# The last round of an expert stage by products, and the order of the weight loads

**Trace summary.** How to read it: one execution, slowest core, us unless ns; L and a number is a source line. 1 busy time by engine, 2 the same in 40 slices (tenths; PEclk the granted TensorE clock), 3 DMA queues, 4 the chain that set the end, 5 groups by cost and what they waited for, 6 DMA issues and landing times.

```text
span 2397.2 us, 57448 instructions
## 1 busy us (share of the span) xinstructions
PE 2179.2 (91%) x22468; PEld 1910.7 (80%) x22468; DVE 1343.5 (56%) x3312; ACT 1008.4 (42%) x2149; POOL 1151.6 (48%) x911
## 2 busy tenths in 40 slices
PE   6749999999999995999899999729999999999997
PEld 6739988899999995777777777628998899999997
DVE  7745544455555552578777786645554455555552
ACT  4433433344444342445545564424443343444442
POOL 4754667654444433214343333244676654444443
PEclk9999999999999997999899999859999999999999
DMA  8522344454444434102211121222433444343442
GB/s 331 201 91 49 80 99 80 98 111 79 99 80 97 92 62 125 43 4 73 73 39 56 56 73 41 86 75 66 98 81 78 99 107 86 92 100 82 100 80 29
DMA packets 129223, 209.41 MB, mean 87 GB/s; under 512 B 24876, under 2 KB 105328, under 8 KB 122864
## 3 DMA queue, kind: packets, MB, share of 16 engines
q0 software_dynamic: 57344, 69.21, 17.6%
q1 hardware_dynamic: 71696, 137.62, 16.7%
HBM read 136.03 MB, written 72.88 MB: 87 GB/s over the span
## 4 chain that ended last, share of the span: by engine, by line
PE 39%; issue 6%; POOL 5%; DVE 4%; DMA 3%; another core or an unknown queue 2%; ACT 1%; POOLq 0%; SPq 0%; DVEq 0%; ACTq 0%
PE bank L637 10%; PE bank L648 10%; PE bank L721 9%; PE bank L809 3%; POOL out_rows L447 2%; POOL slot_table L381 2%; DMA out_rows<-yb,tab 2%; PE bank L842 2%; PE bank L777 1%; PE bank L792 1%; PE bank L881 1%; PE bank L626 1%; PE bank L827 1%; DMA tab<-slot_table 1%
## 5 line engine op out<-in xcount | busy, mean ns | idle before, releaser
L1103 ACT ACTIVATE h<-bank 128x512 f32<-128x512 f32 x512 | 305.6, 597 | 797.5 <-PE bank L637 720.2
L648 PE MATMUL bank<-w2h,hh 128*128 128x256 f32 x2048 | 583.1, 285 | 0.0
L1670 DVE CAST hh<-h 128x512 fp32r<-128x512 f32 x512 | 224.7, 439 | 638.4 <-ACT h L1103 598.6
L648 PE MATMUL bank<-w2h,hl 128*128 128x256 f32 x2048 | 580.5, 283 | 0.0
L648 PE MATMUL bank<-w2l,hh 128*128 128x256 f32 x2048 | 580.4, 283 | 0.0
L428 POOL DMA_INDIRECT xe<-xn_rows,tab x256 | 277.0, 1082 | 343.6 <-issue 214.8
L637 PE MATMUL bank<-xh,w1h 128*128 128x512 f32 x1024 | 408.9, 399 | 18.5 <-ACT h L1103 14.0
L648 PEld LDWEIGHTS bank<-w2h,hh 128*128 128x128 f32 x2048 | 391.9, 191 | 19.1
L637 PE MATMUL bank<-xl,w1h 128*128 128x512 f32 x1024 | 406.6, 397 | 0.0
L648 PEld LDWEIGHTS bank<-w2l,hh 128*128 128x128 f32 x2048 | 392.4, 192 | 17.1
L637 PE MATMUL bank<-xh,w1l 128*128 128x512 f32 x1024 | 400.7, 391 | 0.0
(11 more groups left out here) (209 smaller groups left out, 3270.4 us busy)
## 6 DMA issues: line engine op xcount, KB each, us to landing
stg<-in_L_ffn_w SPq DMA_DIRECT2D x64, 1024.0 KB
xb<-acc SPq DMA_DIRECT2D x9, 1024.0 KB, 8.3
xa<-in_L_attn_x SPq DMA_DIRECT2D x8, 1024.0 KB, 14.3
xn_rows<-xa SPq DMA_DIRECT2D x8, 1024.0 KB
xn_rows<-xn_r SPq DMA_DIRECT2D x8, 1024.0 KB, 5.2
xr<-acc SPq DMA_DIRECT2D x7, 1024.0 KB, 4.9
out_rows<-xr SPq DMA_DIRECT2D x7, 1024.0 KB
slot_table<-pay,idx POOLq DMA_INDIRECT x256
```

Source lines behind the costliest of these rows:

```text
L648: last = pe.matmul(o, a[:, fj, s], c[:, fj, :], start=(fj == 0 and n == 0 and t % 2 == 0), stop=(fj == FJ - 1 and n == 2), skip_group_chec ...
L1103: act.activation(h32[fj % 2][:], bank[fj % 2][:], ACT.Gelu_apprx_tanh).then_inc(f.gelu, 1)
L1670: dve.tensor_copy(hh[:, fj, :], h32[fj % 2][:]).then_inc(f.hh, 1)
```

**Timings so far.**

| what | value |
|---|---|
| time, median of 3 runs | 2401.9 us (2401.65 to 2407.89) |
| profiled execution, its own time | 2399.01 us |
| its span in the profile | 2397.2 us |
| granted TensorE clock over the span | 0.967 of full |
| TensorE busy, matmuls | 2179.2 us (91%) |
| VectorE, ScalarE, GpSimd busy | 56%, 42%, 48% |

**Task.**

```python
def _dispatch_compute(xf, top_expert, w1, w2, capacity):
    tokens, hs = xf.shape
    tpe = jnp.bincount(top_expert, length=NUM_EXPERTS)
    indices = jnp.argsort(top_expert)
    offsets = jnp.concatenate([jnp.zeros((1,), tpe.dtype), jnp.cumsum(tpe)[:-1]])
    slot = jnp.arange(capacity)                      # capacity 1024, 8 experts
    pos = offsets[:, None] + slot[None, :]
    valid = slot[None, :] < tpe[:, None]
    tok_idx = indices[jnp.minimum(pos, tokens - 1)]
    xe = jnp.where(valid[..., None], xf[tok_idx], 0.0)
    h = jax.nn.gelu(jnp.einsum('ech,ehf->ecf', xe, w1), approximate=True)   # up: 256 -> 1024
    ye = jnp.einsum('ecf,efh->ech', h, w2)                                  # down: 1024 -> 256
    tok_safe = jnp.where(valid, tok_idx, tokens)
    out = jnp.zeros((tokens + 1, hs), xf.dtype).at[tok_safe.reshape(-1)].add(ye.reshape(-1, hs))
    return out[:tokens]
...
for k in range(TOP_K):                               # TOP_K = 2
    y = _dispatch_compute(xf, top_experts[:, k].astype(jnp.int32), w1, w2, capacity)
    out = out + y * expert_weights[:, k][:, None]
...
x = x + 0.5 * _L0_ffn_ref(_layernorm(x, axis=-1), ...)
x = x + _L0_attn_ref(_layernorm(x, axis=-1), ...)
x = x + 0.5 * _L0_ffn_ref(_layernorm(x, axis=-1), ...)
```

**Change tried.** In the last round the down products of group 30 are done first, then the up products of group 31, then group 31's down products tile by tile, each tile with a bank of its own; ScalarE scales group 30 ahead of the gelus of group 31, and each tile of group 31 when its products are done. On SyncE, the loads of w1 and w2 take each other's places, and each stands one group earlier against the waits for additions.

```diff
@@ -193,6 +193,12 @@
         spaced = lambda a: a.rearrange("p (q t) -> p t q", t=NT)
         by_tile = lambda a: a.rearrange("p (t q) -> p t q", t=NT)
 
+        def tile_sum(j, t, end):
+
+            if end:
+                return bank[2 + 2 * (j % 2) + t][:, 0:C]
+            return bank[2 + 2 * (j % 2) + t // 2][:, (t % 2) * C:(t % 2 + 1) * C]
+
         def held(eng, sem, value):
 
             eng.wait_ge(sem, value)
@@ -282,11 +288,11 @@
                 def pair(p, wraps):
 
                     for j in range(GE):
-                        q = p * 2 + j // 2
+                        q = p * 2 + j // 2 + 2
                         if j % 2 == 0:
-                            next_w2(q + 1, q + 1 - wraps[j])
+                            next_w1(q, q - wraps)
                         else:
-                            next_w1(q + 2, q + 2 - wraps[j])
+                            next_w2(q, q - wraps)
 
                         held(sp, f.add, p * (GE * GT * 16) + (j + 1) * GT * 16)
                         sp.dma_start(tab[:, j, :, :], tab_t[p * GE + GE + j, :, :, :]).then_inc(tabs[j], 16)
@@ -300,16 +306,16 @@
                 for j in range(GE):
                     sp.dma_start(tab[:, j, :, :], tab_t[j, :, :, :]).then_inc(tabs[j], 16)
                 next_w1(1, 1)
+                next_w2(1, 1)
                 if r == 1:
                     output_store(B - 2)
                     output_store(B - 1)
                 with sp.Fori(0, NP // 2 - 1) as p:
-                    pair(p, (0, 0, 0, 0))
+                    pair(p, 0)
                 sp.wait_ge(R[r].scat1, B * NT * 16)
-                pair(NP // 2 - 1, (0, E, E, E))
+                pair(NP // 2 - 1, E)
                 with sp.Fori(NP // 2, NP - 1) as p:
-                    pair(p, (E, E, E, E))
-                next_w2(TOPK * E - 1, E - 1)
+                    pair(p, E)
 
             ffn(0)
 
@@ -638,14 +644,14 @@
                             n += 1
                     last.then_inc(f.up, 1)
 
-                def down(j, fj, tiles=range(GT)):
+                def down(j, fj, tiles=range(GT), end=False):
 
                     for t in tiles:
                         s = slice(t * P, (t + 1) * P)
-                        o = bank[2 + 2 * (j % 2) + t // 2][:, (t % 2) * C:(t % 2 + 1) * C]
+                        o = tile_sum(j, t, end)
                         for n, (a, c) in enumerate(((hh, w2h), (hh, w2l), (hl, w2h))):
 
-                            last = pe.matmul(o, a[:, fj, s], c[:, fj, :], start=(fj == 0 and n == 0 and t % 2 == 0),
+                            last = pe.matmul(o, a[:, fj, s], c[:, fj, :], start=(fj == 0 and n == 0 and (end or t % 2 == 0)),
                                              stop=(fj == FJ - 1 and n == 2), skip_group_check=True)
                     if fj == FJ - 1:
                         last.then_inc(f.down, 1)
@@ -659,7 +665,7 @@
                         transposes(1, GT * 16, KC)
 
                 def pair(p, last, first):
-                    for j in range(GE - last):
+                    for j in range(GE - 2 * last):
                         for fj in range(FJ):
                             if fj == 0:
                                 if not first or j >= 2:
@@ -683,11 +689,20 @@
                     pair(p, False, False)
                 pair(NP - 1, True, False)
 
+                pe.wait_ge(f.y, (NG - 3) * GT)
+                pe.wait_ge(f.w2l, TOPK * E * FJ)
+                for fj in range(FJ):
+                    pe.wait_ge(f.hl, (NG - 2) * FJ + fj + 1)
+                    down(GE - 2, fj)
+                pe.wait_ge(f.xl, NG * KC)
+                for fj in range(FJ):
+                    up(GE - 1, fj, (NG - 1) * FJ + fj - 1)
+
                 pe.wait_ge(f.y, (NG - 2) * GT)
-                for tiles in (range(GT // 2), range(GT // 2, GT)):
+                for t in range(GT):
                     for fj in range(FJ):
                         pe.wait_ge(f.hl, (NG - 1) * FJ + fj + 1)
-                        down(GE - 1, fj, tiles)
+                        down(GE - 1, fj, (t,), True)
 
 
             pe.wait_ge(R[0].sm_r, 2 * B + 1)
@@ -1115,9 +1130,9 @@
                     if not (isinstance(p, int) and p == 0 and j < 2):
                         act.wait_ge(f.add, (p * GE + j - 1) * GT * 16)
                     for t in range(GT):
-                        if end and t == GT // 2:
-                            act.wait_ge(f.down, NG + 1)
-                        act.activation(yb[j % 2][:, t, :], bank[2 + 2 * (j % 2) + t // 2][:, (t % 2) * C:(t % 2 + 1) * C],
+                        if end and t >= 1:
+                            act.wait_ge(f.down, NG + t)
+                        act.activation(yb[j % 2][:, t, :], tile_sum(j, t, end),
                                        ACT.Copy, scale=tab[:, j, t, 1:2]).then_inc(f.y, 1)
 
                 act.wait_ge(f.w1raw, 16)
@@ -1134,6 +1149,8 @@
 
                 def pair(p, last):
                     for j in range(GE):
+                        if last and j == GE - 2:
+                            weigh(p, j, False)
                         for fj in range(FJ):
                             if not (last and j == GE - 1):
                                 g1 = (p * GE + j + 1) * FJ + fj
@@ -1148,7 +1165,8 @@
                                 high2(fj)
                             if fj == 5 and not (last and j + 2 >= GE):
                                 split_x((j + 2) % GE, p * GE + j + 3)
-                        weigh(p, j, last and j == GE - 1)
+                        if not (last and j == GE - 2):
+                            weigh(p, j, last and j == GE - 1)
 
                 pair(0, False)
                 with act.Fori(1, NP - 1) as p:
```

**Effect.** The edit hardly moved the run time (-0.47%).

| | before | after |
|---|---|---|
| median of 12 runs each | 2401.8 us (2396.8 to 2407.9) | 2391.1 us (2384.4 to 2396.0) |
| ratio to before, 95% interval | | 0.9953 (0.9941 to 0.9965) |
| profiled execution, its own time | 2399.01 us | 2394.98 us |
| its span | 2397.2 us | 2393.1 us |

The ratio is a gain of 11.3 us (8.4 to 14.2).

What follows compares the result with a forecast made beforehand. TensorE should pace each expert stage at 23.4 us a round, but late weight loads and GpSimd's sequence hold it back. From 2401.9 us, gains of 3.6, 4.0 and 9.4 give 2384.9; predicted 2385 us, range 2378 to 2391.

Steps and rivals of the forecast that it cites:

- The late loads and the gelu: Expert stages: ScalarE waits up to 8.44 us for a weight load, delaying the gelu; loads one group earlier end this.
- What stays lost: Early rounds: GpSimd's 25.5 us a round turns 6.7 us (last stage) and 5.6 (first) into gather waits; 3.6 and 4.0 gained.
- The last round: End of either stage: group 30 scaled 10 us earlier, so the last addition starts 4.7 us earlier; 9.4 us in all.
- The step that failed: The sum, 2401.9 - 3.6 - 4.0 - 9.4 = 2384.9, had no term for the second stage's start.
- The way to a loss: 22 lagging rounds: earlier loads slow gathers and additions 0.7 us a round; 2408 us; over 0.3% slower, chance 0.02.

**Why the prediction was right in direction and too high in size.**

The gain comes first from the last round of each expert stage: from group 29's scaling to the last addition 36.2 us instead of 40.6 and 40.9, 4.35 and 4.65 us, 9.0 us in all. A kernel with the new last round alone was 6.7 us faster (3.6 to 9.8). The earlier weight loads give 3 to 4 us in the early rounds of each stage (means of several profiles) and start the second stage 2 to 3 us later; alone they gave 2.6 us (0 to 5.0). Together: 11.3 us (8.4 to 14.2) measured, 17.0 forecast. The median, 2391.1 us, lies at the upper edge of the stated range, 2378 to 2391.

- **The late loads and the gelu.** Forecast: ScalarE's waits for weight loads, up to 8.4 us each, delay the gelus that TensorE needs, and issuing the loads one group earlier ends them. Right. TensorE's 7.6 us of waits for gelus in the second stage became none, and came back (4.8 us, with 2.7 us more for which the profile names no releaser) when the old order was put back alone.
- **What stays lost.** Forecast: GpSimd's sequence of addition, landing, table and gather, 25.5 us a round against TensorE's 23.4, then reaches TensorE through the gathers, and keeps 6.7 us of 10.3 in the second stage and 5.6 of 9.6 in the first. Measured on twelve rounds: 6.6 and 6.9 us. The first stage's gain was 2.8 us, not 4.0. The second stage was right to 0.2 us, and partly by luck: the waits for gathers are 4.3 us there, not 6.7, and most of the rest is a cost that was not counted, the clock. Behind a wait of 1.90 us for a gather, twelve matmuls took 2.56 us instead of 1.43, at a granted clock of 0.50, and that round lost 3.6 us. Nor does the stage repeat so well: with the same order of the loads and the same gathers, three other kernels lost 6.6, 8.7 and 9.6 us in it. The cause was shown directly: with five slot rows scattered in a group instead of six, GpSimd's round fell from 25.4 to 23.9 us, the waits for gathers vanished, twelve rounds took 281.3 us, and the kernel took 2377.0 us.
- **The last round.** Forecast: a new 1.5 us wait for w2's low parts, TensorE otherwise as long as before, but the last addition freed from the landing of group 30's, 4.7 us at either end. Right: the wait is 1.53 us, the gain 4.35 and 4.65. With the last group's products in two halves, and group 30 still first, it was 38.1 us from group 29's scaling to the last addition, so 2.5 to 2.8 us come from doing group 30 first and 1.84 us from the tiles.
- **The step that failed.** The sum had no term for the start of the second stage. There the second expert's w2 load used to stand behind two output stores, one of which waits for a late result; the change puts it ahead of them. One more megabyte is then on the DMA engines while the first gather's rows are fetched, and TensorE, with nothing else to do, starts 1.9 to 2.7 us later. From the first table load to the first transposes it is 12.3 us in all four profiles with w2 behind the stores, one of them with the rest of the change in place, and 14.2 to 15.0 in all four with w2 ahead; SyncE's queue moved 2.23 MB in that stretch in the former and 3.2 to 3.3 MB in the latter. In the changed kernel's profile it is the largest item, 2.7 of the 4.2 us by which the stretches fall short of the forecast (1.2 are the first stage's rounds, 0.4 the last rounds). The Trainium skill (page "DMA: Bandwidth & Descriptors", section "Queues, rings and completion order") says that each DMA engine serves the queue rows with work in turn, packet by packet, so a load on SyncE's queue and a gather on GpSimd's share the engines. The trace agrees as far as it goes: the DMA share is 0.93 to 0.94 from 1610 to 1620 us after, and 0.98 from 1610 to 1615 and 0.45 from 1615 to 1620 before. The Trainium skill's rate for moved bytes (page "DMA: Bandwidth & Descriptors", section "Anatomy of one DMA — SWDGE (gpsimd) path"), 436e9 a second, makes one more megabyte an estimate of 2.4 us. The traces agree: 1.9 to 2.7 us. How much of this the kernel's time loses is open. With the load put back behind the stores the start was 2.6 us shorter, but the twelve rounds behind it, which wait for GpSimd's gathers, took 290.0 us instead of 287.8; up to group 12's scaling 1.2 us were left, and the time was 2390.1 us against 2391.1, which the runs cannot tell apart.
- **The way to a loss.** Forecast as the strongest other way: the moved loads slow every gather and addition by 0.7 us a round. (A loss of 8 us on 2401.9 would have been 2410; the forecast wrote 2408.) It did not happen. Four rounds of GpSimd in the second stage took 100.5 us before (gathers from 1808.2 to 1908.8) and 100.9 after (1811.6 to 1912.5), 0.1 us a round.
- **The remainder.** By the stretches of the traces the change is worth 13.7 us (3.3 + 3.7 in the rounds, by the means of three profiles with the old order of the loads and four with the new, 9.0 in the tails, 2.3 lost at the start), by the times 11.3 (8.4 to 14.2). The 2.4 us between them are inside the interval. The attention between the stages took 655 to 664 us in eight profiles, and its means, 657.1 us with the old last round and 659.3 with the new, leave room for up to 2 us that the change may cost there. That stays open.

**What to carry to other kernels.**

When a wait is to be removed, price the next one in the same rounds before counting the gain: here the weight loads held 10 us, and 6.6 of them belonged as well to the gathers, whose engine had a round about 2 us longer than TensorE's (25.4 against 23.4); shortening that round by one slot row brought 12.7 us in the rounds' traces, about what the whole change had brought. Such a gain hangs on both engines: a start that comes 2.6 us earlier is worth less where the rounds behind it wait for another engine. In a tail, ask which engine paces the last items; giving the last producer's results out one by one should pay only once what stands between (here the landing of the group before) is out of the way. That is read from the releasers of the last additions before; a kernel with the tiles alone was not run. When transfers change places in a queue's program, read every stage in which that program runs, the starts above all, where a megabyte more on the DMA engines is seen by an idle TensorE.

**What the runs showed of the hardware.**

- A wait of 1.9 us on TensorE cost about 3.6 us of its round: the wait, and a stretch at a granted clock of 0.50 behind it, in which twelve matmuls took 2.56 us instead of 1.43. The two other waits of that stage, of 0.47 and 1.92 us, were followed by a clock of 1.00 and cost 0.7 and 2.1 us, so a like wait did not always bring the lower level.
- One megabyte more on SyncE's queue while GpSimd's first gathers were fetched (3.2 to 3.3 MB against 2.23) brought TensorE's start 1.9 to 2.7 us later, in four profiles against four.
- Undisturbed rounds of the expert stages repeat to 0.01 us from execution to execution (23.44 us), and the tails to 0.1 us, while the attention, with the same instructions, varied by 9 us over eight profiles. In tails and starts, differences of 2 to 4 us that medians of four to twelve runs could not separate were plain in the stretches of single traces. The early rounds, in which TensorE waits for other engines, scatter more: twelve of them took 287.8 to 290.9 us in the second stage of four kernels with the same order of the loads and the same gathers.
- In the last round before, four indirect additions of 128 rows started 1.85 us apart with nothing to hold them; the group's first, which waited for the landing of the group before, started 4.7 us after that group's last.
